# Expert 0's tokens stay on chip: gating copies their rows into the token tiles

## The chip, the core and the metric

The kernel runs on one core of a Trainium2 chip. Five engines take their instructions each in its own order and wait for one another with semaphores: TensorE (matrix products and transposes), VectorE, ScalarE, GpSimd, and SyncE, whose queue SP issues nearly all transfers here. The metric is the device time of one launch in microseconds. A profiled execution gives, beside its own time, a trace of every instruction.

## The reference

The model embeds 32 rows of 256 tokens, adds an attention block with random features, and adds a two-level mixture of experts. What matters here is the second part, with E1 = 8 outer experts, S1 = 16 slots each, E2 = 4 inner experts and groups of 64 tokens:

```
xg      = l2norm(layernorm(h)) * scale * gamma_in      # by groups of 64 tokens
logits1 = einsum('bGgd,esd->bGges', xg, l2norm(slots1) * scale)
disp1   = softmax over the tokens of a group;  comb1 = softmax over all 128 slots
slots   = einsum('bGgd,bGges->bGesd', xg, disp1)
yn      = l2norm(slots) * scale * gamma2               # 128 slots of 192 values per group
# for each outer expert k, on its 16 slots of every group:
means   = mean of yn over the slots of each inner group
se2     = l2norm(einsum('bGkmd,kdf->bGkmf', means, w_slot2)) * scale
logits2 = einsum('bGksd,bGkemd->bGksem', yn, se2)      # two softmaxes: disp2, comb2
slots2  = einsum('bGksd,bGksem->bGkemd', yn, disp2)
o       = (v * gelu(gate)) @ w2 + b2,   v, gate = split(slots2 @ w1 + b1)
out2    = einsum(o, comb2);   out = einsum(out2, comb1)
```

So an outer expert needs, of every group, its own 16 rows of `yn`, and its weights `w_slot2[k]`, `w1[k]` and `w2[k]`. All arithmetic is in 32-bit floats; the exact product of two of them is put together from parts ("hi" and "lo") that the engines round and subtract.

## The kernel before

The program is a chain of blocks: `encode`, `attend` (attention and, at its end, the gating of the experts' first level), `experts`, `combine`. All engines meet at the end of a block.

Gating (the last part of `attend`) goes in 16 steps, one for a pair of batch rows. A step computes logits, both softmaxes and the slots. VectorE's `yn_` (L910) scales the slots and puts them into one of two buffers `yn[i % 2]`, which lie in attention's tile `qp[i % 2]`: partition = expert and slot (8 x 16), free = batch, group and value (8 x 192). SP's `store_gates` (L564 to L569) stores the token weights to `combT_d` and the slots to `yn_d` in DRAM, and signals `s_yn[i % 2]`. VectorE waits for that signal before it writes the same buffer two steps later. At the end of the block SP waits for all stores (L575 to L578).

`experts` starts with a stretch for expert 0 alone, in the order of the list `ALONE`; then comes the same stretch for expert k+1 laid between the products of expert k (`BOTH`), seven times, and the last expert's products alone. The lists hold names of steps, and each engine runs its own share of every step in that order:

- `load_front(f)` on SP (L1291 to L1312) loads the token rows of expert f from `yn_d` into `yk`, 16 tiles of 128 rows, 192 values and a second copy of the last 64 (two transfers for each half of the tiles, `s_yk[0]` and `s_yk[1]`), between them the slot weights `w_slot2[f]` into `ws`, and then b1. For expert 0 the first part is only four tiles.
- `turn_slots` i on TensorE (L1425) turns tiles 2i and 2i+1; ScalarE evacuates them (L1802); `means` on VectorE (L1622) sums them, ScalarE rounds the sums (L1819) and GpSimd subtracts (L1937).
- `split_ws` rounds the slot weights on ScalarE (L1809) and subtracts on GpSimd (L1929), which gives `wsh` and `wsl`; `stack_ws` copies a half of the one into the other on ScalarE (L1813).
- `inner` r on TensorE (L1439 to L1443) is the product of the means with the slot weights: ten matmuls of 384 columns. It needs `stack_ws` and the means of its rows. `var`, `scale`, `turn_inner`, `logits` and so on follow it.
- `up` (L1540 to L1544) and `down` (L1560) are the products with `w1` and `w2`. `split_w1` rounds and subtracts `w1` on ScalarE (L1798) and GpSimd (L1923).

Each partition has a long tile `arena` whose front the expert stage uses for `yk`, `ykT`, `ws` and others. Before the change it exists only after `attend`: attention's own tiles lie in the same place until then.

## Time and profile before

| | |
|---|---|
| Median of 3 runs | 1507.83 us (1506.47 to 1508.27) |
| Profiled execution: its own time | 1508.2 us |
| Profiled execution: span of its instructions | 1506.3 us |
| Busy share of TensorE, VectorE, ScalarE, GpSimd | 86%, 61%, 49%, 32% |
| Mean granted clock of TensorE | 0.969 of 2.4 GHz |

The span is the time from the first instruction to the last. "PE" is TensorE's matmuls, "PEld" its weight loads, "DVE" VectorE, "ACT" ScalarE, "POOL" GpSimd, "SPq" SyncE's queue. The clock is given as a share of full speed: 1.00 is 2.4 GHz and 0.50 is 1.2 GHz. A shown wait names what ended it, as the profile infers it.

### The profile page before, as it was taken

Reading aid. Unit: us, or ns where it says so; the run is one execution under the profiler, and the core shown is the slowest. Engines: PE = TensorE matmul, PEld = TensorE weight load, DVE = VectorE, ACT = ScalarE, POOL = GpSimd, SP = SyncE. Lnnn points to the kernel's source line nnn. Section 1 sums busy time; section 2 is a strip of 40 time slices with the busy share of each in tenths; the row PEclk is TensorE's granted clock in tenths of the full one; section 3 lists DMA queues with packets and bytes.
Section 4 is the critical chain, followed back from the end, with each engine's and each line's share of the span. In section 5 each row is a group of like instructions: output and inputs, shape, how many; then the busy total and the mean of one; then the engine's idle time right before and its main releaser. Section 6 shows DMA issues by size and latency. Waiting matters only on the chain. (4 is left out here: it accounts for less than half of the span.)

```text
span 1506.3 us, 27245 instructions
## 1 busy us (share of the span) xinstructions
PE 1300.5 (86%) x9592; PEld 1075.6 (71%) x9592; DVE 923.9 (61%) x1864; ACT 737.1 (49%) x1536; POOL 476.0 (32%) x383
## 2 busy tenths in 40 slices
PE   4389999999979974799999999999999999998745
PEld 2266666666657754689888888888898888897633
DVE  7727677767778882845656557556565475562234
ACT  5366555655627762464554544544646445453100
POOL 2603344334442221342242332332423333322100
PEclk9999999999999995999999999999999999999977
DMA  2000000000003435052642632625436226237697
GB/s 40 0 1 22 15 19 23 22 12 22 23 29 127 152 151 149 15 143 76 151 125 78 185 84 79 187 73 138 137 84 185 85 76 184 83 115 215 205 294 251
DMA packets 168296, 152.73 MB, mean 101 GB/s; under 512 B 26449, under 2 KB 162738, under 8 KB 168210
## 3 DMA queue, kind: packets, MB, share of 16 engines
q1 hardware_dynamic: 163858, 145.30, 33.1%
q10 hardware_dynamic: 4352, 6.29, 1.1%
q8 instruction: 53, 0.87, 0.3%
q14 instruction: 33, 0.27, 0.1%
HBM read 97.03 MB, written 41.94 MB: 92 GB/s over the span
## 5 line engine op out<-in xcount | busy, mean ns | idle before, releaser
L1923 POOL TENSOR_TENSOR x_w1l<-x_w1r,x_w1h 128x1024 fp32r<-128x1024 f32 x64 | 152.5, 2383 | 246.7 <-ACT x_w1h L1798 246.7
L1869 ACT ACTIVATE x_gl<-pair,x_b1T 128x512 f32<-128x512 f32 x128 | 87.9, 687 | 234.2 <-PE pair L1544 234.0
L1722 DVE SCALAR_TENSOR_TENSOR x_av<-pair,x_b1T,x_gl 128x512 f32<-128x512 f32 x128 | 95.9, 749 | 154.5 <-ACT x_gl L1869 153.9
L1560 PE MATMUL pair<-x_w2r,x_av 128*128 128x192 f32 x1024 | 177.8, 327 | 6.9 <-DVE x_av L1722 6.3
L1560 PEld LDWEIGHTS pair<-x_w2r,x_av 128*128 128x128 f32 x1024 | 166.6, 190 | 9.6 <-DVE x_av L1722 8.0
L1540 PE MATMUL pair<-x_sAh,x_w1h 128*128 128x512 f32 x256 | 111.3, 435 | 11.3 <-POOL x_w1l L1923 8.6
L828 DVE RECIPROCAL a_rden<-a_den 96x512 f32<-96x512 f32 x32 | 107.0, 3343 | 2.7 <-ACT a_den L980 2.7
L1541 PE MATMUL pair<-x_sAl,x_w1h 128*128 128x512 f32 x256 | 101.2, 395 | 0.0
L1543 PE MATMUL pair<-x_sB,x_w1h 128*128 128x512 f32 x256 | 101.0, 394 | 0.0
L1542 PE MATMUL pair<-x_sAh,x_w1l 128*128 128x512 f32 x256 | 100.9, 394 | 0.0
L1544 PE MATMUL pair<-x_sB,x_w1l 128*128 128x512 f32 x256 | 100.6, 393 | 0.0
L1622 DVE TENSOR_REDUCE arena<-arena 128x128 f32<-128x512 f32 x64 | 67.2, 1093 | 23.3 <-ACT arena L1802 23.3
L609 PE MATMUL pair<-a_fs,rfs 64*128 64x512 f32 x192 | 52.8, 627 | 29.8 <-ACT a_fs L938 29.8
L1502 PE MATMUL pair<-arena 128*128 128x128 f32 x512 | 66.3, 278 | 7.4 <-ACT arena L1846 7.4
L1502 PEld LDWEIGHTS pair<-arena 128*128 128x128 f32 x512 | 62.0, 191 | 10.6 <-ACT arena L1846 9.8
L1952 POOL TENSOR_TENSOR x_exd<-x_exd,x_rzi 128x512 f32<-128x512 f32 x32 | 33.3, 1040 | 114.0 <-DVE x_rzi L1693 114.0
L938 ACT ACTIVATE a_fs<-pair,cst 128x1024 f32<-128x1024 f32 x48 | 53.3, 1110 | 30.5 <-PE pair L600 30.5
L1798 ACT ACTIVATE x_w1h<-x_w1r 128x1024 fp32r<-128x1024 f32 x64 | 67.2, 1049 | 0.0
L951 ACT ACTIVATE a_kp<-pair 128x1024 f32<-128x1024 f32 x48 | 49.0, 1021 | 33.3 <-PE pair L623 31.9
L1463 PE MATMUL pair<-arena 128*128 128x128 f32 x512 | 64.0, 279 | 0.9 <-issue 0.9
L1094 POOL TENSOR_SCALAR a_xc<-a_h,a_mv,a_f 128x192 f32<-128x192 f32 x64 | 63.6, 1007 | 1.7
L1540 PEld LDWEIGHTS pair<-x_sAh,x_w1h 128*128 128x128 f32 x256 | 48.4, 189 | 22.0 <-POOL x_w1l L1923 8.1
(239 smaller groups left out, 3097.9 us busy)
## 6 DMA issues: line engine op xcount, KB each, us to landing
x_w1r<-in_L_ffn_w SPq DMA_DIRECT2D x64, 256.0 KB, 3.2
x_w1r<-in_L_ffn_w SPq DMA_DIRECT2D x128, 128.0 KB, 3.1
yn_d<-a_qp SPq DMA_DIRECT2D x16, 768.0 KB, 3.4
x_w2r<-in_L_ffn_w SPq DMA_DIRECT2D x32, 384.0 KB, 3.3
x_oS<-x_os SPq DMA_DIRECT2D x128, 96.0 KB, 2.2
c_o2b<-o_d SPq DMA_DIRECT2D x16, 768.0 KB, 10.3
arena<-yn_d SPq DMA_DIRECT2D x14, 768.0 KB, 6.9
h_d<-a_h SPq DMA_DIRECT2D x16, 384.0 KB, 2.4
```

What stands on the lines that cost most here:

```text
L828: v.reciprocal(rden[:, b, :], den[:, b, :]).then_inc(o_rcp, 1)
L1502: ins = mm(bank[slots2_bank(k, i)][:, j * P:(j + 1) * P], yk[:, 4 * q + j, c * P:(c + 1) * P], dm[:, 4 * q + j, :], start=True, stop=True)
L1540: mm(out, wh[:, 0, c, cols], sAh[:, e, :], start=True, stop=False)
L1541: mm(out, wh[:, 0, c, cols], sAl[:, e, :], start=False, stop=False)
L1542: mm(out, wl[:, 0, c, cols], sAh[:, e, :], start=False, stop=False)
L1543: mm(out, wh[:, 1, c, cols], sB[:, e, :], start=False, stop=False)
L1544: ins = mm(out, wl[:, 1, c, cols], sB[:, e, :], start=False, stop=True)
L1560: ins = mm(out, av[:, (NHC * e + h) % (NHC + 2), cols], w2r[e % 2][:, h, :], start=h == 0, stop=h == NHC - 1)
L1622: ins = v.reduce_sum(mT[:, c, r * P:(r + 1) * P].rearrange("p (m q) -> p m q", q=2 * GQ), ykT[:, c, 512 * r:512 * (r + 1)].rearrange("p (m ...
L1722: v.scalar_tensor_tensor(av[:, n % (NHC + 2), :], bank[n % 2][:, :], b1T[:, c:c + 1], gl[n % 2][:, :], ALU.add, ALU.mult).then_inc(u_act, 1)
L1869: f_(gl[n % 2][:, :], bank[2 + n % 2][:, :], ACT.Gelu_apprx_tanh, bias=b1T[:, c:c + 1]).then_inc(u_gl, 1)
L1923: p.tensor_tensor(w1l[j % 2][:, :, :, :].rearrange("p a c n -> p (a c n)"), w1r[j % 2][:, :, :, :].rearrange("p a c n -> p (a c n)"), w1h[ ...
```

## The change

Four things are done.

1. After each store to `yn_d`, `store_gates` issues two more transfers, from the sixteen partitions of expert 0 in `yn[i % 2]` straight into tile i of `yk` (named `first` there): 128 rows of 192 values, and again their last 64 values. The three transfers of a step signal one semaphore, 48 a step. Ahead of the first copy SP waits for attention's last products, because the place was `eT`.
2. The slot weights of expert 0 are loaded by SP after attention's last store of `h2`, ahead of the first gating step.
3. The end of the gating block does not wait for the stores of `yn_d` any more. TensorE waits for the copies of the first 14 tiles before `turn_slots` 0 and of the last two before `turn_slots` 7; SP waits for all of them before it loads expert 1.
4. In `load_front` of experts 1 to 7 the slot weights come ahead of both halves of the tiles. `split_ws` leads `ALONE`, and on GpSimd it is two instructions, the second half of the rows first, so that `stack_ws` waits only for that. `inner` waits for both.

So that the new targets exist during attention, `arena` is allocated first, attention's `eT`, `et`, `z` and several constants and tiles are placed in it, and the small gating tiles `lc`, `ld`, `cT` and `dT` go into free parts of `qp`.

```diff
@@ store_gates, in attend
             sp.wait_ge(sl_y, 2 * i + 2)
             sp.dma_start(g["yn_d"].rearrange("t e s b q d -> t (e s) (b q d)")[i], yn[i % 2]).then_inc(s_yn[i % 2], 16)
+            if i == 0:
+                sp.wait_ge(v_mm, NI)
+                sp.wait_ge(qk_mm, NC_ * NI)
+            rows = yn[i % 2][0:NS, :].rearrange("s (x d) -> s x d", d=D)
+            sp.dma_start(first[:, i, 0:D], rows[:, :, :]).then_inc(s_yn[i % 2], 16)
+            sp.dma_start(first[:, i, D:2 * P], rows[:, :, P:D]).then_inc(s_yn[i % 2], 16)
 
         for n in range(NI):
             store_h2(n)
+        ws = g["arena"][:, NB * P:NB * P + 2 * E2 * D].rearrange("p (c n) -> p c n", c=2)
+        sp.dma_start(ws[:, 0, :], g["w_slot2"][0, 0:P, :]).then_inc(g["ws_loaded"], 16)
+        for r in two:
+            sp.dma_start(ws[r * (D - P):(r + 1) * (D - P), 1, :], g["w_slot2"][0, P:D, :]).then_inc(g["ws_loaded"], 16)
         for i in range(NI):
             store_gates(i)
         for u in two:
             sp.wait_ge(s_h2[u], 16 * NI // 2)
             sp.wait_ge(s_cT[u], 16 * NI // 2)
-            sp.wait_ge(s_yn[u], 16 * NI // 2)
@@ yn_, on VectorE
             if b == 0 and i >= 2:
-                dve.wait_ge(s_yn[i % 2], 16 * (i // 2))
+                dve.wait_ge(s_yn[i % 2], 48 * (i // 2))
@@ ALONE
-    ("turn_slots", 0), ("turn_slots", 1), ("split_ws", 0), ("means", 0), ("turn_slots", 2), ("stack_ws", 0), ("turn_slots", 3), ("inner", 0), ("means", 1),
+    ("split_ws", 0), ("turn_slots", 0), ("turn_slots", 1), ("turn_slots", 2), ("means", 0), ("stack_ws", 0), ("turn_slots", 3), ("inner", 0), ("means", 1),
@@ load_front, in experts
-            src = g["yn_d"].rearrange("t e s b q d -> e (s b q) t d")[f]
-            half = FIRST_TILES if isinstance(f, int) and f == 0 else TE // 2
-            for h, tiles in enumerate((slice(0, half), slice(half, TE))):
-                sp.dma_start(yk[:, tiles, 0:D], src[:, tiles, :]).then_inc(s_yk[h], 16)
-                sp.dma_start(yk[:, tiles, D:D + DB], src[:, tiles, P:D]).then_inc(s_yk[h], 16)
-                if h == 0:
-                    if exists(f - 1):
-                        sp.wait_ge(ws_lo, 1)
-                        sp.wait_ge(ws_lo, f)
-                    sp.dma_start(ws[:, 0, :], g["w_slot2"][f, 0:P, :]).then_inc(s_ws, 16)
-                    for r in two:
-                        sp.dma_start(ws[r * DB:(r + 1) * DB, 1, :], g["w_slot2"][f, P:D, :]).then_inc(s_ws, 16)
+            if isinstance(f, int) and f == 1:
+                for u in two:
+                    sp.wait_ge(g["yn_stored"][u], 48 * NB // 4)
+            if not (isinstance(f, int) and f == 0):
+                sp.wait_ge(ws_lo, 1)
+                sp.wait_ge(ws_lo, 2 * f)
+                sp.dma_start(ws[:, 0, :], g["w_slot2"][f, 0:P, :]).then_inc(s_ws, 16)
+                for r in two:
+                    sp.dma_start(ws[r * DB:(r + 1) * DB, 1, :], g["w_slot2"][f, P:D, :]).then_inc(s_ws, 16)
+                src = g["yn_d"].rearrange("t e s b q d -> e (s b q) t d")[f]
+                for h in two:
+                    tiles = slice(h * TE // 2, (h + 1) * TE // 2)
+                    sp.dma_start(yk[:, tiles, 0:D], src[:, tiles, :]).then_inc(s_yk[h], 16)
+                    sp.dma_start(yk[:, tiles, D:D + DB], src[:, tiles, P:D]).then_inc(s_yk[h], 16)
@@ turn_slots, on TensorE
             if i == 0:
-                pe.wait_ge(s_yk[0], 32 * f + 32)
+                if k is None:
+                    for u in two:
+                        pe.wait_ge(g["yn_stored"][u], 48 * (NB // 4 - 1))
+                else:
+                    pe.wait_ge(s_yk[0], 32 * f)
...
-            if i == (FIRST_TILES // 2 if k is None else 4):
-                pe.wait_ge(s_yk[1], 32 * f + 32)
+            if i == 4 and k is not None:
+                pe.wait_ge(s_yk[1], 32 * f)
+            if i == 7 and k is None:
+                for u in two:
+                    pe.wait_ge(g["yn_stored"][u], 48 * (NB // 4))
@@ inner, on TensorE
                 pe.wait_ge(ws_hi, 2 * f + 2)
+                pe.wait_ge(ws_lo, 2 * f + 2)
@@ split_ws, on GpSimd
-            p.tensor_tensor(wsl[:, :, :].rearrange("p c n -> p (c n)"), ws[:, :, :].rearrange("p c n -> p (c n)"),
-                            wsh[:, :, :].rearrange("p c n -> p (c n)").bitcast(F32), ALU.subtract).then_inc(ws_lo, 1)
+            for c in (1, 0):
+                p.tensor_tensor(wsl[:, c, :], ws[:, c, :], wsh[:, c, :].bitcast(F32), ALU.subtract).then_inc(ws_lo, 1)
@@ placement, in build
+        arena = sb("arena", [P, ARENA])
+        eT = arena[:, 0:NB * P].rearrange("p (b n) -> p b n", b=NB)
+        et = arena[:, NB * P:NB * (P + R * 64)].rearrange("p (b r u) -> p b r u", b=NB, r=R)
...
-    cT = [sb(f"cT{i}", [P, 2, S]) for i in two]
-    dT = [sb(f"dT{i}", [P, 4, P]) for i in two]
+    cT = [t[:, QY + 8 * P:QY + 12 * P].rearrange("p (b s) -> p b s", b=2) for t in qf]
+    dT = [t[:, QY:QY + 4 * P].rearrange("p (t n) -> p t n", t=4) for t in qf]
```

SP's queue from gating's last step to the first loads of `experts`. Before, `a_qp` holds the slots, L1298 and L1299 load tokens, and L1304 and L1306 slot weights:

```order
L567 DMA combT_d<-a_cT 128x2x256
L569 DMA yn_d<-a_qp 128x1536
L117 UNCONDITIONAL_BRANCH
L1289 UNCONDITIONAL_BRANCH
L1298 DMA arena<-yn_d 128x4x192
L1299 DMA arena<-yn_d 128x4x64
L1304 DMA arena<-in_L_ffn_w_slot 128x768
L1306 DMA arena<-in_L_ffn_w_slot 64x768 x2
L1298 DMA arena<-yn_d 128x12x192
L1299 DMA arena<-yn_d 128x12x64
L1312 DMA x_b1r<-in_L_ffn_b 32x128
L1326 DMA x_w1r<-in_L_ffn_w 128x2x256
```

And after the change, where L576 and L577 are the new copies and L1324, L1338 and L1340 load b1 and w1:

```order
L569 DMA combT_d<-a_qp 128x2x256
L571 DMA yn_d<-a_qp 128x1536
L576 DMA arena<-a_qp 128x1x192
L577 DMA arena<-a_qp 128x1x64
L118 UNCONDITIONAL_BRANCH
L1299 UNCONDITIONAL_BRANCH
L1324 DMA x_b1r<-in_L_ffn_b 32x128
L1338 DMA x_w1r<-in_L_ffn_w 128x2x256
L1340 DMA x_w1r<-in_L_ffn_w 64x2x256 x2
```

The four token loads and three weight loads of expert 0 are gone from behind the block's end, and two copies stand ahead of it.

ScalarE at the same place, before. L1802 evacuates turned tiles, L1809 is `split_ws`, L1819 rounds means, L1813 is `stack_ws`:

```order
L117 UNCONDITIONAL_BRANCH
L1789 UNCONDITIONAL_BRANCH
L1802 ACTIVATE arena<-pair 128x2x256 x2
L1809 ACTIVATE x_wsh<-arena 128x1536
L1819 ACTIVATE x_mh<-arena 128x256
L1802 ACTIVATE arena<-pair 128x2x256
L1813 ACTIVATE x_wsh<-x_wsl 64x768
L1802 ACTIVATE arena<-pair 128x2x256
```

And after, with L1829 for `split_ws`, L1822 for the evacuations, L1839 for the means and L1833 for `stack_ws`:

```order
L118 UNCONDITIONAL_BRANCH
L1809 UNCONDITIONAL_BRANCH
L1829 ACTIVATE x_wsh<-arena 128x1536
L1822 ACTIVATE arena<-pair 128x2x256 x3
L1839 ACTIVATE x_mh<-arena 128x256
L1833 ACTIVATE x_wsh<-x_wsl 64x768
L1822 ACTIVATE arena<-pair 128x2x256
```

The rounding of the weights has moved ahead of all evacuations, and the means' rounding behind the third.

SP's loads of expert 1, before:

```order
L1298 DMA arena<-yn_d 128x8x192
L1299 DMA arena<-yn_d 128x8x64
L1304 DMA arena<-in_L_ffn_w_slot 128x768
L1306 DMA arena<-in_L_ffn_w_slot 64x768 x2
L1298 DMA arena<-yn_d 128x8x192
L1299 DMA arena<-yn_d 128x8x64
L1312 DMA x_b1r<-in_L_ffn_b 32x128
```

And after, where L1311 and L1313 load the weights and L1317 and L1318 the tokens:

```order
L1311 DMA arena<-in_L_ffn_w_slot 128x768
L1313 DMA arena<-in_L_ffn_w_slot 64x768 x2
L1317 DMA arena<-yn_d 128x8x192
L1318 DMA arena<-yn_d 128x8x64
L1317 DMA arena<-yn_d 128x8x192
L1318 DMA arena<-yn_d 128x8x64
```

The weights have moved from between the two halves of the tiles to ahead of them.

## Rows read from the trace of the kernel before

**Rows 1.** Waits of 571 to 600 us: engine, line, releaser: us, times, longest.

```profile
PE pair L1425 <- DMA arena<-yn_d: 22.9, 2, 15.0
```

**Rows 2.** Timeline: start us, us, engine, line, operation, count, idle before.

```profile
563.33 0.35 SPq L569 DMA_DIRECT2D yn_d<-a_qp  x1
...
567.12 0.38 SPq L1298 DMA_DIRECT2D arena<-yn_d  x1
...
567.60 1.76 DVE L1613 MEMSET arena<- 64x2048 f32 x1 [4.30 <-PEq L117]
...
571.04 1.97 PE L1425 MATMUL pair<-cst,arena 128*128 128x128 f32 x8 [15.01 <-DMA arena<-yn_d]
...
573.67 2.02 DVE L1622 TENSOR_REDUCE arena<-arena 128x128 f32<-128x512 f32 x2 [4.16 <-ACT arena L1802]
...
576.40 1.48 ACT L1809 ACTIVATE x_wsh<-arena 128x1536 fp32r<-128x1536 f32 x1 [2.76 <-DMA arena<-in_L_ffn_w_slot]
...
577.79 0.40 ACT L1819 ACTIVATE x_mh<-arena 128x256 fp32r<-128x256 f32 x1
...
577.96 3.42 POOL L1929 TENSOR_TENSOR x_wsl<-arena,x_wsh 128x1536 fp32r<-128x1536 f32 x1 [16.10 <-ACT x_wsh L1809]
...
580.86 1.97 PE L1425 MATMUL pair<-cst,arena 128*128 128x128 f32 x8 [7.85 <-DMA arena<-yn_d]
...
581.34 0.73 POOL L1937 TENSOR_TENSOR x_ml<-arena,x_mh 128x256 fp32r<-128x256 f32 x1
...
582.63 0.84 ACT L1813 ACTIVATE x_wsh<-x_wsl 64x768 fp32r<-64x768 f32 x1
...
583.52 0.69 PE L1439 MATMUL pair<-x_wsh,x_mh 128*128 128x384 f32 x1 [0.70 <-ACT x_wsh L1813]
```

**Rows 3.** Two lines of SP: ns min/median/max, first and last start.

```profile
L569 SPq DMA_DIRECT2D yn_d<-a_qp x16: 350/351/351, 458.3 to 563.3; - x16
...
L578 SPq EVENT_SEMAPHORE  x1: 28/28/28, 566.6 to 566.6; - x1
```

**Rows 4.** DMA issues of 567 to 568.5: size, us to landing.

```profile
arena<-yn_d SPq DMA_DIRECT2D x1, 384.0 KB, 3.4
...
arena<-yn_d SPq DMA_DIRECT2D x1, 128.0 KB, 3.4
```

**Rows 5.** Timeline of VectorE in gating: two uses of one slot buffer.

```profile
456.91 1.40 DVE L910 SCALAR_TENSOR_TENSOR a_qp<-a_fs,a_sr,g2r 128x192 f32<-128x192 f32 x4
...
468.69 1.08 DVE L910 SCALAR_TENSOR_TENSOR a_qp<-a_va,a_sr,g2r 128x192 f32<-128x192 f32 x3
```

**Rows 6.** Timeline at the start of experts 1, 2 and 4.

```profile
648.19 0.60 PE L1425 MATMUL pair<-cst,arena 128*128 128x128 f32 x4
...
648.64 1.49 ACT L1809 ACTIVATE x_wsh<-arena 128x1536 fp32r<-128x1536 f32 x1 [1.83 <-DMA arena<-in_L_ffn_w_slot]
...
656.10 0.50 PE L1540 MATMUL pair<-x_sAh,x_w1h 128*128 128x512 f32 x1 [0.95 <-POOL x_w1l L1923]
...
750.14 0.60 PE L1425 MATMUL pair<-cst,arena 128*128 128x128 f32 x4
...
750.94 1.49 ACT L1809 ACTIVATE x_wsh<-arena 128x1536 fp32r<-128x1536 f32 x1 [0.76 <-DMA arena<-in_L_ffn_w_slot]
...
947.14 1.20 SPq L1306 DMA_DIRECT2D arena<-in_L_ffn_w_slot  x2
...
954.77 0.60 PE L1425 MATMUL pair<-cst,arena 128*128 128x128 f32 x4
```

**Rows 7.** DMA issues of 943 to 950: the two weight loads' landing.

```profile
arena<-in_L_ffn_w_slot SPq DMA_DIRECT2D x2, 192.0 KB, 5.1
```

**Rows 8.** Stretches: length, PE busy (count), granted clock, DMA share, GB/s.

```profile
583.50:587.00 3.50, 3.48 (x11) 0.50 0.97 294
...
592.00:595.00 3.00, 3.00 (x10) 0.50 0.00 0
...
601.00:603.00 2.00, 2.00 (x19) 0.98 0.04 8
```

More of the change, by code:

```diff
@@ L101, in build @@
         bank = [pair[i // 2][:, 512 * (i % 2):512 * (i % 2) + 512] for i in range(8)]
+        arena = sb("arena", [P, ARENA])
+        eT = arena[:, 0:NB * P].rearrange("p (b n) -> p b n", b=NB)
+        et = arena[:, NB * P:NB * (P + R * 64)].rearrange("p (b r u) -> p b r u", b=NB, r=R)
+        z = arena[:, NB * (P + R * 64):NB * (P + R * 64 + R * U)].rearrange("p (b r u) -> p b r u", b=NB, r=R)
+        rest = arena[:, NB * (P + R * 64 + R * U):ARENA]
+        wv, gam, bet, gin, g2r = (rest[:, D * i:D * (i + 1)] for i in range(5))
+        wqk = rest[:, 5 * D:5 * D + 2 * NC_ * P].rearrange("p (c g n) -> p c g n", c=NC_, g=2)
+        spare = rest[:, 5 * D + 2 * NC_ * P:]
+        ws_loaded = sem("ws_loaded")
+        yn_stored = [sem(f"yn_stored{i}") for i in range(2)]
         with ExitStack() as cw:
-            wqk = sb("wqk", [P, NC_, 2, P], c=cw)
-            wv = sb("wv", [P, D], c=cw)
             rfs = sb("rfs", [P, 2, M], c=cw)
@@ L107, in build @@
             phiT = sb("phiT", [F, 2, P], c=cw)
-            gam = sb("gam", [P, D], c=cw)
-            bet = sb("bet", [P, D], c=cw)
-            gin = sb("gin", [P, D], c=cw)
-            g2r = sb("g2r", [P, D], c=cw)
-            z = sb("z", [P, NB, R, U], c=cw)
-            et = sb("et", [P, NB, R, 64], c=cw)
-            eT = sb("eT", [P, NB, P], c=cw)
             with ExitStack() as c0:
@@ L118, in build @@
                 attend(nc, c1, lambda n: sem("at_" + n), lambda n, s, dt=F32: sb("a_" + n, s, dt, c1), bank, locals())
-        arena = sb("arena", [P, ARENA])
         late = sem("late")
@@ L483, in attend @@
     fs = [sb(f"fs{c}", [P, R, 2, 256]) for c in range(NC_)]
-    kp = sb("kp", [P, 4, H, M])
+    kp = g["spare"][:, 0:4 * H * M].rearrange("p (t h m) -> p t h m", t=4, h=H)
     qp = [sb(f"qp{i}", [P, NC_, 2, R, 2, P]) for i in two]
-    va = sb("va", [P, R, 2, 4, 64])
+    va = g["spare"][:, 4 * H * M:4 * H * M + R * 512].rearrange("p (r b t d) -> p r b t d", r=R, b=2, t=4)
     kvT = sb("kvT", [P, 2, KT])
@@ L504, in attend @@
     xn = sb("xn", [P, NB, R, XW])
-    lc = sb("lc", [P, 4, P])
-    ld = sb("ld", [P, 4, P])
+    qf = [t[:, :, :, :, :, :].rearrange("p c g r b n -> p (c g r b n)") for t in qp]
+    QY = 2 * GQ * D
+    lc, ld = (t[:, QY + 4 * P:QY + 8 * P].rearrange("p (t n) -> p t n", t=4) for t in qf)
     mx = sb("mx", [P, 4])
     md = sb("md", [P, 2, GQ])
-    cT = [sb(f"cT{i}", [P, 2, S]) for i in two]
-    dT = [sb(f"dT{i}", [P, 4, P]) for i in two]
+    cT = [t[:, QY + 8 * P:QY + 12 * P].rearrange("p (b s) -> p b s", b=2) for t in qf]
+    dT = [t[:, QY:QY + 4 * P].rearrange("p (t n) -> p t n", t=4) for t in qf]
     ssq = sb("ssq", [P, 2, GQ])
@@ L519, in attend @@
     xnT = [fs[i][0:F, :, :, :].rearrange("p r a n -> p (r a n)") for i in two]
+    first = eT[:, :, :].rearrange("p (t u) n -> p t (u n)", u=2)
     yn = [qp[i][:, :, :, :, :, :].rearrange("p c g r b n -> p (c g r b n)")[:, 0:2 * GQ * D] for i in two]
@@ L534, in attend @@
     sl_cp, sl_y = [sem(f"sl_copied{b}") for b in two], sem("sl_y")
-    s_cT, s_yn = [sem(f"combT_stored{i}") for i in two], [sem(f"yn_stored{i}") for i in two]
+    s_cT, s_yn = [sem(f"combT_stored{i}") for i in two], g["yn_stored"]
     block = ctx.enter_context(nc.Block())
@@ L1199, in experts @@
     yk = front(P, 1, TE, D + DB)[:, 0]
+    ws = front(P, 1, 2, E2 * D)[:, 0]
     ykT = front(P, 1, 2, TE * P)[:, 0]
     mT = front(P, 1, 2, ROWS)[:, 0]
-    ws = front(P, 1, 2, E2 * D)[:, 0]
     wsh, wsl = (sb(n, [P, 2, E2 * D], F32R) for n in ("wsh", "wsl"))
@@ L1240, in experts @@
     s_zero = sem("b1_cleared")
-    s_ws, s_b1, s_b2 = sem("ws_loaded"), sem("b1_loaded"), sem("b2_loaded")
+    s_ws, s_b1, s_b2 = g["ws_loaded"], sem("b1_loaded"), sem("b2_loaded")
     s_yk = [sem(f"yk_loaded{h}") for h in two]
@@ L1263, in experts @@
     S2_BANKS = (2, 5, 6, 3)
-    FIRST_TILES = 4
     def slots_bank(k, i):
@@ L1811, in stack_ws @@
         def stack_ws(f):
-            act.wait_ge(ws_lo, f + 1)
+            act.wait_ge(ws_lo, 2 * f + 1)
             f_(wsh[DB:P, 1, :], wsl[DB:P, 1, :].bitcast(F32), ACT.Copy).then_inc(ws_hi, 1)
```

## The prediction

> **What bounds the kernel now.** I began with the list of waits around the place where gating ends and the first expert begins, because the diff works there. TensorE waits twice for token tiles that come back from `yn_d`, 22.9 us in all [rows 1]; and the SP queue, before it may leave gating's block, waits until 566.6 for the store of `yn_d` that left at 563.33 [rows 2, 3]. In the timeline ScalarE waits 2.76 us for the slot weights [rows 2]. The waiting is real work lost: for those 20 us no engine has anything else to do.
>
> The timeline of the same stretch says in which order the pieces come [rows 2]. The last store of slots leaves at 563.33. SP waits for its landing, all engines meet at the block's end, SP issues its first load at 567.12 and VectorE its first instruction at 567.60. TensorE turns the first four tiles at 571.04. The slot weights, queued behind them, are split on ScalarE at 576.40 and on GpSimd from 577.96; the other twelve tiles come at 580.86; and the first product of the expert's weights, `inner(0)` at L1439, starts at 583.52. Two chains end almost together there: the late tiles at 580.86 + 1.97 = 582.83, and the weights at 582.63 + 0.84 = 583.47. Taking away one alone would give little; the change takes away both.
>
> Then I looked for what could use up the gain later: the loads of the tiles and weights of experts 1 to 7, whose order in SP's queue the change also alters [rows 6, 7], the buffer whose reuse the new copies could delay [rows 5], and TensorE's clock [rows 8].
>
> **The end of gating.** SP no longer waits for the store. It issues two copies after it. The same kind of issue takes 0.38 us (567.12) and about 0.5 with its gap, so SP is free at about 563.33 + 0.43 + 0.43 + 0.5 = 564.7. Before, SP's wait ended at 566.6, its next issue came 0.5 later (567.12) and VectorE 1.0 later (567.60) [rows 2, 3]. The same distances give SP at 565.2 and the other engines at about 565.7. This is 1.9 us by itself. The copies of the last pair land 3.4 us after issue at the latest if I take the rows of the nearest kind (four tiles of 768-byte runs, 384 KB; the same in 256-byte runs, 128 KB [rows 4]; a copy moves a quarter of either): at 564.2 + 3.4 = 567.6. From above I take the late tiles of before, 13.7 us from SP's first load to their use (567.12 to 580.86 [rows 2]): 578. Only the eighth turn needs them, and it stands behind `inner(1)` in the order, some 15 us after `inner(0)` begins. So neither end costs anything.
>
> **The new start of expert 0.** The order is now split, turns. Each step with its duration from [rows 2]:
> - ScalarE rounds the weights (`split_ws`), 1.48 us: 565.7 to 567.2. They were loaded at gating's start, so nothing is waited for.
> - GpSimd's difference, 3.42 us for 1536 columns, becomes two instructions of 768. Between 0.73 us for 256 columns and 3.42 for 1536 the cost is 2.1 ns a column and 0.19 us a piece, so 1.80 each: 567.3 to 569.1 and to 570.9. The split in two costs 0.2 us.
> - TensorE turns tiles from 565.7, 0.98 us a pair of tiles at the low clock. ScalarE evacuates them once the rounding is over, so that VectorE's sum can start at about 568.5 (bounds: 2.63 us after the first turn as before, 568.3, and 2.63 us after the rounding, 569.8). Its two instructions take 2.02: 570.5.
> - ScalarE rounds the means, 0.40: 571.0. It then copies the stacked half (`stack_ws`), 0.84: 571.9. GpSimd's difference of the means, 0.73, runs from 571.0 to 571.8.
> - `inner(0)` starts at 571.9 to 572.0 instead of 583.52: 11.6 us earlier.
>
> Three steps (both halves and the means on GpSimd; the sum on VectorE; `stack_ws`) end within a microsecond, so an error in one moves the result by about that. VectorE's clearing of 1.76 us, which is unchanged, lies at 565.7 to 567.5, before its sum. The third evacuation stands just after `stack_ws` as before, hence the second sum starts as far behind `inner(0)` as before. From here on each instruction waits for other instructions only. The first loads that SP issues here, b1 and w1, need no longer queue behind the tiles and weights (2 MB and 0.75 MB by their shapes) and come earlier than their users. So the shift should last.
>
> **Experts 1 to 7.** SP now issues the weights first, then the eight early tiles. The bytes ahead of the tiles' end are the bytes that were ahead of the weights' end, so I expect the tiles to land when the weights landed before. ScalarE took the weights at 648.64 after a wait, and TensorE needs the tiles at 648.19: 0.45 us are lost at expert 1. In exchange the weights come early, and the 0.95 us that TensorE waits for GpSimd at 656.10, whose cause is the late split, go. Expert 2: 750.94 against 750.14, 0.8 lost. At expert 4 the last weight issue is at about 947.8 and lands 5.1 later, 952.9, and the turn is at 954.77: 1.9 us to spare [rows 6, 7]. The others are alike. Sum: 0.45 - 0.95 + 0.8 = +0.3 us; GpSimd's eight divided instructions lie beside a TensorE that does not wait for them, 0 to 1.4 us (eight times 0.2), taken as 0.
>
> **Gating's copies.** Thirty-two copies of 96 and 32 KB are added. VectorE must wait for them before it writes the buffer again. It ends a buffer at 456.91 + 1.40 = 458.31 and begins it again at 468.69 [rows 5]: 10.4 us. The copies are issued by about 459.7 and land by 463.1 at 3.4 us, 5.6 us early. SP needs some 2 us of issue in a period of 7.0 (sixteen stores from 458.3 to 563.3 [rows 3]). Cost 0; if the cover is gone, each microsecond over counts 14 times. At the start one wait for attention's last products of `eT` and `wqk` is met already, since they stand ahead of all of gating in TensorE's order. The 768 KB of weights go at the start of gating, where nothing else is loaded. Moving attention's tiles changes no instruction, order or size: 0.
>
> The Trainium skill speaks against this edit (SBUF — State Buffer, "Door 1: The DMA port swizzle"): a transfer's bandwidth follows the number of SBUF ports that its partitions reach, and sixteen neighbouring partitions reach four of sixteen. As an estimate from that page, a copy's 96 KB through a quarter of 436 GB/s take 0.9 us rather than 0.2, which stays below the 5.6 us found above; no row here has such a source, and the sum by it would be the same.
>
> **The sum.** Profiled execution 1508.2: minus 11.6, plus 0.3, is 1496.9. It lay 0.4 above the median of 1507.83, so I predict 1496.5.
>
> **The rivals.**
> 1. *The clock comes back earlier.* TensorE idles for 15.0 us before 571.04 [rows 2], its clock falls to the lower level (0.50, 1.2 GHz), and the first two weight products run there: 11 matmuls in 3.48 us, 0.32 each; at 601 to 603 it is at 0.98 [rows 8]. Now there are more than 3 us of turns close ahead of `inner(0)`, where a wait of 7.85 lay before [rows 2]. If both products of ten matmuls run at the upper level, where each matmul takes half, each saves 1.6: 1493.3. Against it: the sequence after `inner(0)` is unchanged, and the clock was low again at the second product, 0.50 at 592 to 595. By the Trainium skill (TensorE: Matmul & The Clock Gate, "Part 1: The HAM clock gate") an array that was idle starts at half clock and gets the full one once it has been kept busy; the fall agrees with the rows, and by its rule the gain would be this rival's.
> 2. *The tiles of experts 1 to 7 come late.* Their small runs could land 1.5 us after the time at which the weights landed. Expert 1 and 2 lose 1.5 more each, the experts with slack 1.9 nothing or, if that slack is less than the one I saw, 0.5 each: about 5 us, 1501.6. For it: TensorE is never idle there, so nothing absorbs it. Against: equal bytes in one queue.
> 3. *Gating is paced by the copies* (slower than before). If two copies from sixteen partitions need over 9 us to land, VectorE waits in each of 14 reuses. From 0.8 us of excess on the gain is gone; with 2 us it is 1496.5 + 28 = 1524. For it: the late tiles took over 10 us behind a full queue. Against: a pair of batches brings 1.15 MB in 7.0 us (768 KB of slots, 256 KB of gates and 128 KB of copies), 164 GB/s, and at 583.5 to 587 the engines moved 294 [rows 8].
> 4. *Nothing arrives.* The expert's start is held by something that the waits do not show, such as code that must first come to an engine, or the shift is lost at a later load: 1507.8. Against: VectorE started 0.5 us after SP, with nothing of the kind.
>
> **Chances.** Forecast 0.68, its own range 1494.5 to 1499; rival 1 0.12; rival 2 0.12; rival 3 0.04; rival 4 0.04. Leaving out both last and the edges of the first two gives 1492.8 to 1501.5. A change of under 0.2% (3.0 us) cannot be told from none here. All of forecast, 1 and 2 lie beyond it: faster 0.92, same 0.04, slower 0.04.
>
> **What would show it.** Right: the first expert's rounding of the weights some 2 us after the last store is issued, without a DMA wait; the first product of L1439's step at about 572; TensorE's first stall for `yn_d` gone; the start of up-projection of expert 0 some 11.5 us earlier; TensorE waiting under 1 us for tiles at experts 1 and 2 and not after. Wrong: VectorE waiting for a DMA at the slots' scaling in gating; a late barrier; TensorE waiting at each expert's first turn; or another level of the clock between 566 and 590.

## The result: 7 us faster by the medians, where 11.3 were forecast

| kernel | median, us | runs | its profiled execution | span |
|---|---|---|---|---|
| before | 1507.94 (1504.30 to 1512.73) | 10 | 1508.2 | 1506.3 |
| changed | 1500.84 (1493.78 to 1502.61) | 10 | 1501.13 | 1499.4 |

The ratio is 0.9941, 95% interval 0.9922 to 0.996: between 6.0 and 11.8 us faster. It agrees with the means, 1499.2 and 1508.1 us, which lie 8.9 us apart; the medians lie 7.1 apart. The forecast of 1496.5 lies below the median by 4.3 us; the range, 1492.8 to 1501.5, holds it. The forecast 11.3 us lie just inside the interval, so the times alone do not show that something was missed. The traces do, and the account below goes by them.

The timeline of the changed kernel around the end of gating answers [rows 2] (columns as there):

```profile
569.11 0.36 SPq L571 DMA_DIRECT2D yn_d<-a_qp  x1
569.51 0.56 SPq L576 DMA_DIRECT2D arena<-a_qp  x1
570.11 1.25 SPq L577 DMA_DIRECT2D arena<-a_qp  x1
572.02 1.49 ACT L1829 ACTIVATE x_wsh<-arena 128x1536 fp32r<-128x1536 f32 x1 [5.47 <-PEq L118]
...
572.19 3.82 PE L1444 MATMUL pair<-cst,arena 128*128 128x128 f32 x16 [10.57 <-DMA yn_d<-a_qp]
572.49 1.76 DVE L1633 MEMSET arena<- 64x2048 f32 x1 [3.41 <-PEq L118]
...
573.59 3.58 POOL L1950 TENSOR_TENSOR x_wsl<-arena,x_wsh 128x768 fp32r<-128x768 f32 x2 [5.95 <-ACT x_wsh L1829]
...
574.80 2.02 DVE L1642 TENSOR_REDUCE arena<-arena 128x128 f32<-128x512 f32 x2 [0.40 <-ACT arena L1822]
...
576.86 0.42 ACT L1839 ACTIVATE x_mh<-arena 128x256 fp32r<-128x256 f32 x1 [1.06 <-DVE arena L1642]
577.30 0.84 ACT L1833 ACTIVATE x_wsh<-x_wsl 64x768 fp32r<-64x768 f32 x1
...
578.22 0.66 PE L1459 MATMUL pair<-x_wsh,x_mh 128*128 128x384 f32 x1 [2.21 <-ACT x_wsh L1833]
...
632.05 0.35 SPq L1311 DMA_DIRECT2D arena<-in_L_ffn_w_slot  x1
```

Read it from its first row. The last slot store leaves at 569.11, in [rows 2] at 563.33: gating ends 5.8 us late. From that store to `inner(0)` it takes 578.22 - 569.11 = 9.1 us, before 20.2. So the part of the change that was meant to bring something brought 11.1 us, and gating, which was forecast to cost nothing, took 5.8 back. The rest of the kernel adds to it: from `inner(0)` to the first load of expert 1 it takes 53.8 us (632.05 - 578.22) instead of 55.8 (639.29 - 583.52), and from there to the end of the span 867.3 instead of 867.0. In sum 5.8 - 11.1 - 1.9 + 0.3 = -6.9, the difference of the spans.

The row of L1444 names a store to `yn_d` as what ended TensorE's wait. That is the profile's inference and not the cause. The turns begin 3.1 us after the last store, as in comb_first below (567.80 after 564.71), where the profile names the meeting of the engines.

Where gating loses is in two views. The list of waits of ScalarE from 450 to 572 us (engine, line, releaser: us in total, times, longest), first the one row of the kernel before that belongs to the same step, then two of the changed kernel:

```profile
ACT a_cT L1017 <- PE pair L734: 22.1, 15, 2.2
...
ACT a_qp L1028 <- DMA combT_d<-a_qp: 20.9, 10, 3.1
ACT a_qp L1028 <- PE pair L745: 7.8, 5, 2.2
```

and the timeline of SP over one step of the kernel before, then of SP and of that line of ScalarE in the changed one:

```profile
523.93 0.35 SPq L569 DMA_DIRECT2D yn_d<-a_qp  x1
524.32 0.43 SPq L567 DMA_DIRECT2D combT_d<-a_cT  x1
...
520.20 0.36 SPq L571 DMA_DIRECT2D yn_d<-a_qp  x1
520.59 0.56 SPq L576 DMA_DIRECT2D arena<-a_qp  x1
521.19 1.24 SPq L577 DMA_DIRECT2D arena<-a_qp  x1
522.48 0.61 SPq L569 DMA_DIRECT2D combT_d<-a_qp  x1
...
527.16 0.60 ACT L1028 ACTIVATE a_qp<-pair 128x512 f32<-128x512 f32 x1 [2.71 <-DMA combT_d<-a_qp]
```

ScalarE writes the token weights `cT` of a step (L1028) into one of two buffers and must wait until SP's store of `combT_d` has read what stood there. Before, that store followed the slot store at once: 524.32 behind 523.93. Now two copies stand between them in the same queue, 0.56 and 1.24 us of issue, and it leaves 2.3 us after the slot store instead of 0.4. ScalarE waits for it ten times, where before all fifteen waits of that line were for TensorE. A step takes 7.29 us in the kernel before, until the last two, which are shorter. In the changed kernel the four longest waits, 2.22 to 3.10 us, are each followed by a late slot store. The step after the wait shown takes 8.16 us; the others take 7.67, 7.74 and, near the end, 6.25 instead of 5.32.

That is only part. The sixteen slot stores (L571) begin at 461.43, before at 458.33, so 3.1 us are gone before the first copy exists; the fifteen steps behind it take 107.7 us instead of 105.0, which is the other 2.7. The stretches of TensorE before the first store (length, busy and count, granted clock, DMA share, GB/s), first of the kernel before:

```profile
430.00:433.00 3.00, 1.03 (x6) 1.00 0.00 0
433.00:436.00 3.00, 1.89 (x16) 1.00 0.00 0
436.00:439.00 3.00, 3.00 (x19) 1.00 0.02 5
439.00:442.00 3.00, 1.73 (x13) 1.00 0.36 134
```

then of the changed kernel:

```profile
433.00:436.00 3.00, 2.54 (x13) 0.58 0.00 0
436.00:439.00 3.00, 2.35 (x11) 0.50 0.03 5
439.00:442.00 3.00, 3.00 (x10) 0.50 0.72 211
442.00:445.00 3.00, 3.00 (x15) 0.71 0.69 183
```

The column to read is the clock. It falls from 2.4 to 1.2 GHz at about 434 in the changed kernel and not in the one before, after TensorE had been idle for 2.41 us, until 432, in both. The same sixteen logit matmuls take 3.79 us instead of 2.05:

```profile
435.52 2.05 PE L720 MATMUL pair<-phiT,a_fs 96*128 96x128 f32 x16 [1.11 <-ACT a_fs L1011]
...
436.65 3.79 PE L731 MATMUL pair<-phiT,a_fs 96*128 96x128 f32 x16 [1.11 <-ACT a_fs L1022]
```

The next four take 3.62 instead of 1.88. Whether this is the change's doing or luck of one execution is what half of the experiments are about.

### The profile page after: what moved, and what is told of

Same layout as the page of the kernel before. It is cut to its first block and busy times, and to the rows that moved or that the text cites. A ratio compares the mean times of both kernels' runs of the same rounds, so it can differ in the third digit from the quotient of the medians.

```text
span 1499.4 us, 27294 instructions
## 1 busy us (share of the span) xinstructions
PE 1305.5 (87%) x9592; PEld 1077.5 (72%) x9592; DVE 924.1 (62%) x1864; ACT 736.5 (49%) x1536; POOL 477.9 (32%) x391
## 5 line engine op out<-in xcount | busy, mean ns | idle before, releaser
L1562 PE MATMUL pair<-x_sAh,x_w1l 128*128 128x512 f32 x256 | 101.2, 395 | 0.0
L962 ACT ACTIVATE arena<-pair 128x1024 f32<-128x1024 f32 x48 | 49.0, 1022 | 33.2 <-PE pair L634 31.8
```

What stands on the lines that cost most here:

```text
L1562: mm(out, wl[:, 0, c, cols], sAh[:, e, :], start=False, stop=False)
```

## The experiments

Four questions: does the late `combT_d` store pace gating, or the copies' traffic? Does the start of gating lose to TensorE's clock, or to the weights' transfer? Does this fall of the clock belong to the change, or does it come and go? And what is still to be had at the end of gating? Each kernel was profiled once, and its times are compared with runs of the kernel before taken beside it, whose median was 1507.87, 1507.55 or 1508.34 us.

**comb_first.** The changed kernel with one thing moved: the next step's token weights are stored ahead of this step's slots and copies. (The wait ahead of the first turn also asks for 15 tiles instead of 14. It holds nothing up: the turns start with the meeting of the engines.)

```diff
+        def store_comb(i):
             sp.wait_ge(c_exp, i + 1)
             sp.dma_start(... combT_d ...[i], cT[i % 2][:, :, :]).then_inc(s_cT[i % 2], 16)
         def store_gates(i):
+            if i == 0:
+                store_comb(0)
+            if i + 1 < NI:
+                store_comb(i + 1)
             sp.wait_ge(sl_y, 2 * i + 2)
```

> The changed kernel, with the store of the next step's token weights (combT_d) issued ahead of this step's slot store and copies instead of behind them. Theory Q (in SP's queue the copies push that store back by about 1.8 us, and ScalarE, which waits for its landing before it writes the buffer again, paces gating): no wait of ScalarE for combT_d, gating steps of 7.29 us again, last slot store at 563.3 instead of 569.1, median 5 to 7 us below the changed kernel's 1500.8, so about 1495. Rival T (the copies' traffic itself, from sixteen partitions, slows gating): order does not matter, last slot store at about 569, time 1500 to 1502.

Measured 1497.64 us (1494.27 to 1499.29, 6 runs), ratio 0.9928 [0.9908, 0.9948], beside 1507.87 for the kernel before. ScalarE's waits over the same stretch, against the two rows of the changed kernel above:

```profile
ACT a_qp L1034 <- PE pair L751: 22.0, 15, 2.2
```

No wait for a DMA is left at that line. The stores run from 459.68 to 564.71, 105.0 us for fifteen steps as before; the 2.7 us are back. That is Theory Q's mechanism, but not its marks: the last store was to leave at 563.3 and the median to be 5 to 7 us below the changed kernel's; it is 3.2 below, and the intervals of the two ratios overlap, so the times alone do not tell these kernels apart. What is not back is 1.4 us before the first store: the clock was 0.50 from 434 to 440.5 here too.

**before_comb_first.** The same move in the kernel before, where nothing stands between the two stores.

> The kernel before with the same earlier store of the token weights and nothing else. Theory Q: ScalarE did not wait for that store there, so nothing changes: last slot store at 563.3, time within 0.2% of the kernel before. Rival: the order alone shortens a step (ScalarE's 0.6 us of token weights wait for something unseen); then several us faster than before.

1507.86 us (1502.03 to 1512.38, 10 runs), ratio 1.0007 [0.999, 1.0024]; stores from 458.4 to 563.4. The move by itself is worth nothing: what it repairs in comb_first is the change's own damage.

**copies_twice.** comb_first with two more copies of the same rows in each of the first twelve steps, into memory that nobody reads.

```diff
+            if i < TWINS:
+                sp.dma_start(twin[:, i, 0:D], rows[:, :, :]).then_inc(s_yn[i % 2], 16)
+                sp.dma_start(twin[:, i, D:2 * P], rows[:, :, P:D]).then_inc(s_yn[i % 2], 16)
```

> The first of these kernels (token weights stored first) with the two copies of each of the first twelve gating steps issued a second time, to a spare place of the same shape. Theory Q: SP then issues for some 4.6 us in a step of 7.3 and the slot buffer still has time, so the step stays at 7.29 and the time at 1495, within 1.5 us of that kernel. Rival T: 24 more copies cost gating another 5 us or more, last slot store at 569 or later, time over 1500.

1494.43 us (1492.83 to 1498.15, 4 runs), ratio 0.9909 [0.9886, 0.9933]. Fifteen steps take 105.0 us (462.33 to 567.36) with the copies doubled in twelve of them. Neither their bytes nor the 1.8 us more of SP's issue a step pace gating, as long as the token weights are stored first. Its first store was the latest of all, 462.3, and its clock was low from about 431 to 444: the start varies with the clock and not with the copies. The median is 3.2 us below comb_first's, where it was to be within 1.5. No saving was to be expected from more copies, so a difference of 3 us between two medians of four and six runs is not yet an effect.

**weights_early.** The other half alone: expert 0's weights are loaded during gating and the tiles lie in the front block, but there are no copies on chip, the tiles of expert 0 come from `yn_d` behind gating as before, and the block's end waits for the slot stores again. The new order of the loads of experts 1 to 7 and the new start of `ALONE` stay.

```diff
-            sp.dma_start(first[:, i, 0:D], rows[:, :, :]).then_inc(s_yn[i % 2], 16)
-            sp.dma_start(first[:, i, D:2 * P], rows[:, :, P:D]).then_inc(s_yn[i % 2], 16)
```

> The changed kernel without the copies: expert 0's tiles are loaded from yn_d behind the end of gating as before the change, and the end of gating waits for the last slot store again; the slot weights are still loaded at gating's start and rounded first. Theory Q: gating ends at 563.3. The late tiles no longer queue behind 768 KB of weights and come some 2 to 3 us sooner than 580.9, so inner(0) starts at 580 to 581.5 instead of 583.5 (changed kernel 578.2); with the gain of 0.5 to 1 us at experts 1 and 2: 1503 to 1505. Rival: the late tiles alone set the start and gain nothing from the weights' absence: inner(0) at 583, time 1507.

1503.18 us (1498.49 to 1509.15, 10 runs), ratio 0.9969 [0.9951, 0.9987]. No ScalarE wait for a DMA, fifteen steps in 105.05 us, but the first store at 459.8: the 1.4 us at the start are there without a single copy. `inner(0)` starts at 582.3, 1.2 us earlier than in [rows 2] although gating ended 1.5 late; 580 to 581.5 had been expected. By the medians this kernel gains 4.7 us and comb_first 10.2. Of the 4.7 the trace gives the early weights and the new start of `ALONE` 2.7, the shorter way from the last slot store to `inner(0)` (17.4 us instead of 20.2); the rest comes later and was not traced to a cause.

**placement_only.** The kernel before with the new places of the tiles in memory and with `split_ws` in two instructions on GpSimd, the weights neither early nor reordered.

> The kernel before with the changed kernel's places in memory (attention's tiles in the front block, lc, ld, cT and dT in the qp buffers), the split of ws in two halves and the wait of inner for its low part; no copies on chip, the weights of expert 0 loaded behind gating, the old order of expert 0. Theory P (the fall of the clock at 434 comes with the places, since five kernels with them show it and two without do not): clock 0.50 from 434 to about 440 or later, the first slot store at 459.7 to 461.4, the last at 564.8 to 566.4, inner(0) 1.4 to 3 us later than before's 583.5, median 1508.5 to 1511. Rival E (it needs the early load of the weights, or it is chance from kernel to kernel): clock 1.00 at 434 to 440, first store 458.3 to 458.5, the median that of before.

1508.94 us (1504.05 to 1512.51, 11 runs), ratio 1.0002 [0.9988, 1.0016] beside 1508.34. The profiled execution shows the fall, its stretches of TensorE:

```profile
430.00:433.00 3.00, 0.95 (x3) 0.78 0.00 0
433.00:436.00 3.00, 3.00 (x13) 0.50 0.00 0
436.00:439.00 3.00, 1.89 (x9) 0.50 0.00 0
```

Its first store is at 461.10 and its last at 566.11, 2.8 us later than in [rows 3], and `inner(0)` at 585.5 is 2.0 later. Theory P's marks are met (the clock falls at 432 already, not at 434), its median of 1508.5 to 1511 at the lower end. But the time does not differ from that of before: the interval goes from 1.8 us faster to 2.4 us slower, which leaves room for most of P's loss and for none. The early weights are acquitted: they are not in this kernel, and where they are, their transfer starts at 439, five us after the fall.

**before_start_fill.** The kernel before with 21 matmuls of 128 columns whose result nobody reads, where TensorE is idle around 430 and 435.

```diff
+        def fill(k):
+            for _ in range(k):
+                mm(bank[3][:, 0:P], ident, ident, start=True, stop=True)
...
             if A:
                 KV(n)
+            else:
+                fill(14)
             if B:
                 PROJ(m, 1)
...
         XNT(0)
+        fill(7)
         LOG(0)
```

> The kernel before with the 21 fillers at gating's start (14 between the last two output projections, 7 ahead of the first logits) and nothing else. Theory C1 (the fall of TensorE's clock at 434 belongs to the changed kernels: the kernel before keeps 1.00 there without help): nothing to gain, the first slot store stays at 458.3 to 458.6 and the median within 1.5 us of before's. Rival C2 (the fall comes and goes from execution to execution in every kernel, and the profile of before only happened to show none): the profile looks the same, but the median of the runs falls by 1.5 to 3 us and they scatter less.

1503.94 us (1501.41 to 1506.74, 11 runs), ratio 0.9972 [0.996, 0.9984]: 4.4 us faster by the medians, 2.4 to 6.0 by the interval, with a standard deviation of 1.5 us instead of 2.2. Its profile shows nothing gained (first store 458.65, last 563.69, as in [rows 3]), because the profiled execution of before had no fall to begin with. That is what C2 forecast, with a gain larger than its 1.5 to 3 us: many executions of the kernel before would lose time to a low clock which its profile happens not to show. The single profile can't show this, so it is argued and not shown. The mean granted clock of each run points the same way, if loosely: of before's runs the one of 1512.13 us had 0.964, the one of 1504.11 had 0.970, but the one of 1504.89 had 0.964 too; of the changed kernel's the one of 1502.61 had 0.966 and that of 1493.78 had 0.973.

**after_start_fill.** The changed kernel with the same 21 fillers.

> The changed kernel as it is, with the same 21 fillers as in start_fill at gating's start and nothing else. Theory C: the clock stays at 1.00 between 433 and 444 (in the changed kernel 0.50 from 433.8 to 443.5), the first slot store is issued at 458.4 instead of 461.4, and the time falls by 3.0 us, to about 1497.8; the 2.7 us that the 15 further steps lose to the late weight store (108 us instead of 105) stay. Rival W: the first store stays within 0.5 us of 461.4. Rival S: the first steps come earlier, but the steps catch up in any case and the last store stays at 569.

1494.22 us (1492.57 to 1495.94, 6 runs), ratio 0.9902 [0.9883, 0.9921]. The same stretches as above:

```profile
430.00:433.00 3.00, 3.00 (x28) 1.00 0.03 5
433.00:436.00 3.00, 3.00 (x26) 1.00 0.00 0
436.00:439.00 3.00, 3.00 (x24) 1.00 0.00 0
439.00:442.00 3.00, 2.17 (x14) 1.00 0.75 225
```

The clock holds, although DMA traffic is as high as in the changed kernel from 439 on, and the first store leaves at 458.62: the 3.1 us were the clock. In all five kernels with these fillers it stays at 1.00 there and the first store leaves between 458.6 and 458.9. The steps behind take 106.35 us; ScalarE waits for `combT_d` 12 times, 22.5 us. So the copies' cost, 1.4 us here, 2.7 in the changed kernel, also varies with the execution. The time fell by more than the 3.0 us expected, 6.6 by the medians and 1.8 to 10 by the two intervals combined.

**act_last.** comb_first, with the last step's narrow copy issued by ScalarE beside SP.

```diff
+            if i + 1 < NI:
                 sp.dma_start(first[:, i, D:2 * P], rows[:, :, P:D]).then_inc(s_yn[i % 2], 16)
...
+        act.wait_ge(sl_y, 2 * NI)
+        act.dma_start(first[:, NI - 1, D:2 * P], ...[:, :, P:D]).then_inc(s_yn[(NI - 1) % 2], 16)
```

> The kernel of comb_first, in which the last step's narrow copy (192 B pieces) is issued by ScalarE, after VectorE's last slots, and not by SyncE, so that the two issues lie beside each other. Theory I (the issue time of SyncE at the end of gating counts): in comb_first SyncE issues 0.36, 0.55 and 1.26 us from 564.71 to 566.96 and the barrier comes at 567.6; without the last issue the two sets end at about 566.1, so inner(0) of expert 0 stands at about 572.9 instead of 573.8 and the time is 0.9 us under comb_first's, about 1496.7. Rival L (the landing of the copies decides, not their issue): nothing moves, inner(0) stays at 573.8.

1493.34 us (1489.94 to 1496.29, 6 runs), ratio 0.9894 [0.9872, 0.9915]. The timeline around the last store:

```profile
566.08 0.36 SPq L577 DMA_DIRECT2D yn_d<-a_qp  x1
566.08 0.68 ACTq L1072 DMA_DIRECT2D arena<-a_qp  x1
566.47 0.55 SPq L582 DMA_DIRECT2D arena<-a_qp  x1
567.71 1.49 ACT L1839 ACTIVATE x_wsh<-arena 128x1536 fp32r<-128x1536 f32 x1 [4.22 <-PEq L118]
```

ScalarE starts the weights 1.6 us after the last store, in the changed kernel 2.9; `inner(0)` follows the last store by 7.8 us, in comb_first by 9.1. (The narrow copy's pieces are of 256 B; the expectation has them wrong.) In the trace Theory I holds with 1.3 us for the forecast 0.9: the issue counted, not the landing. The median is 4.3 us below comb_first's, and the two ratios with their intervals combined give 0.7 to 9.5 us; 1.3 lie inside, and the rest of the 4.3 has no mark in the trace. The absolute mark, 573.92, did not move, as this execution's start was 1.3 us later than comb_first's (first store at 461.02).

**start_fill.** act_last with the 21 fillers.

> act_last with 21 more matmuls of 128 columns whose result nobody reads: 14 on TensorE between the last two output projections of attention (idle from 429.7 to 432.1) and 7 between gating's first transposes and its first logits (idle for 1.1 us at 435). Theory C (the us lost before the first slot store is TensorE's clock): in comb_first the granted clock is 0.50 from 434 to 440.5, in the kernel before 1.00, with the same instructions; with the gaps filled it stays at 1.00, the first logits take 2.05 us and not 3.78, and the first slot store is issued at 458.3 to 458.5 instead of 459.7. Every later mark is 1.3 us earlier, about 1495.4. Rival W (the loss is the traffic of expert 0's weights, or the tiles' new places): the clock may stay at 1.00 but the first slot store stays at 459.7, the time at act_last's.

1491.00 us (1486.79 to 1492.05, 6 runs), ratio 0.9874 [0.9854, 0.9895], the fastest kernel of the study. First store 458.77, last 563.79, where before's was at 563.33, and `inner(0)` at 571.64: 11.9 us before [rows 2]'s 583.52. With the copies' cost, the clock's fall and the last issue on SP all gone, the step stands 0.3 us from where the prediction put it, 571.95.

**both_fill.** start_fill with 72 more fillers at the end of gating.

```diff
+            if i + 1 == NI:
+                pe.wait_ge(d_exp, NI)
+                fill(8)
             SLOTS(i, 0)
...
+        fill(34)
+        pe.wait_ge(sl_y, 2 * NI - 1)
+        fill(30)
```

> start_fill with fillers at the end of gating as well: 8 matmuls before the last step's first slots, 34 behind its last ones and 30 more after the next to last half of the slots is normalised, so that TensorE has work from 554.5 to about 566 instead of idle 9.7 us. Theory H (TensorE comes to the transposes and inner(0) of expert 0 at the low clock only because it idled before them): the clock is 1.00 at 567, the 16 transposes L1450 take about 2.0 us and not 3.82, the ten matmuls from 573.84 take 0.34 us each and not 0.52, load_front(1) comes 2 to 3 us earlier than in start_fill. Rival N: the wait after the transposes (2.2 us for the rounding of ws) hides them, and the 5 us idle behind inner(0) takes the clock down again anyway; at most 1 us, or a loss of up to 4 us if the clock is low and the fillers themselves run past the barrier.

1496.88 us (1493.58 to 1498.77, 6 runs), ratio 0.9922 [0.9902, 0.9942]: 5.9 slower than start_fill. The timeline of TensorE shows each filler as two records, and I had counted the time of one:

```profile
557.32 14.56 PE L694 MATMUL pair<-cst 128*128 128x128 f32 x128
572.35 1.07 PE L1467 MATMUL pair<-cst,arena 128*128 128x128 f32 x8 [0.48 <-PEq L118]
```

64 fillers took 14.56 us, 0.23 each, and held up the meeting of the engines until 572. The transposes behind it did run at the upper clock, 8 in 1.07 us instead of 1.9.

**short_fill.** The same with 4, 17 and 12 fillers.

> both_fill with the fillers at the end of gating counted by what each took there, 0.21 us at the full clock (two records of 0.106): 4 before the last slots, 17 behind them (3.6 us) and 12 behind the next to last normalising (2.5 us), so that they end at about 565, ahead of the barrier at 565.4. Theory H: the clock is 1.00 at 566, inner(0) at 571.4 with its ten matmuls 0.34 us each and not 0.52; load_front(1) 2 us earlier than start_fill's, median about 1489. Rival N (both_fill showed it: from inner(0) to the first yn_d load of expert 1 it took 55.9 us, start_fill 55.2, though both_fill had the clock at 1.00 before): what the clock gives in the transposes the 2.2 to 2.8 us wait for ws and x_ml takes back, and the clock falls in the gaps behind inner(0) anyway: within 1 us of start_fill, median 1490 to 1492.

1491.82 us (1487.44 to 1495.20, 5 runs), ratio 0.989 [0.9869, 0.9912]: no faster than start_fill. The timeline of TensorE:

```profile
565.78 1.07 PE L1467 MATMUL pair<-cst,arena 128*128 128x128 f32 x8 [1.14 <-PEq L118]
...
567.63 1.14 PE L1467 MATMUL pair<-cst,arena 128*128 128x128 f32 x8 [0.79 <-ACT arena L1845]
...
571.60 0.66 PE L1482 MATMUL pair<-x_wsh,x_mh 128*128 128x384 f32 x1 [2.82 <-POOL x_ml L1980]
```

The transposes are done 0.65 us earlier than at the low clock, `inner(0)` starts at 571.60 as in start_fill (571.64), since GpSimd's difference of the means sets it; and by then the clock is low again (0.66 for the first of its matmuls). Rival N.

## Why the prediction came out as it did

**The end of gating and the start of expert 0** (forecast: `inner(0)` 11.6 us earlier): the mechanism was right. Counted from the last slot store it is 11.1. The half microsecond is in the issue of the copies, for which I had taken 0.43 us each from [rows 2]; they take 0.56 and 1.25. act_last takes the longer one off SP and gets 12.35 (20.19 less 7.84). The steps between came as worked out: the rounding 1.49, GpSimd's halves 1.8 each, the sum 2.02, and `stack_ws` with 0.84 last. The start of the up-projection of expert 0, forecast 11.5 us earlier, came 7.2 earlier (636.30 for 643.53).

**Gating's copies** (forecast: 0): this step failed. The term was put at nothing and cost 2.7 us in the profiled execution. I looked for one buffer whose reuse the copies delay, the slot buffer [rows 5], and for the traffic; both were as I said, VectorE waits for no transfer. But I did not list what is queued behind the copies on SP. It is the store of the token weights, and ScalarE has little slack for its buffer. The issue on SP, put at some 2 us a step, was 2.8 (0.36 + 0.56 + 1.25 + 0.61). The third rival named the copies' landing and VectorE as the place where gating could be paced; the place was their issue, and ScalarE. That sixteen neighbouring partitions reach four of sixteen ports, as the Trainium skill has it (SBUF — State Buffer, "Door 1: The DMA port swizzle"), was weighed there with an estimate of 0.9 us a copy. The copies of 96 KB landed 4.0 us after issue (median), the stores of 768 KB issued just ahead of them 3.3; no run here shows how much of that is the ports. It did not pace gating: with the copies doubled fifteen steps took 105.0 us, as without.

**TensorE's clock at gating's start** was not in the sum, neither as a cost nor as a width. In the profiles it explains 3.1 of the 5.8 us by which gating ended late. How much of the gap to the forecast in the medians it explains stays open: the fillers made the kernel before faster too. With fillers in both, the change as it stands is worth 1503.94 to 1494.22, ratios of 0.9972 and 0.9902 to the kernel before, a quotient of 0.9930, with the two intervals combined 7 to 14 us: nothing more precise.

**Rival 1** (the clock returns earlier, up to 3.2 us): in part. From `inner(0)` to expert 1's first load the profiled execution gained 1.9 us. The first product still ran at 0.50. The second began at the upper clock (its second matmul took 0.34 us, those from 587.20 on 0.52), then the clock was 0.50 from 587 to 590 and full from 591 to 600. In the kernel before it was 0.50 from 591 to 601, of which [rows 8] shows a part. By the Trainium skill (TensorE: Matmul & The Clock Gate, "Part 1: The HAM clock gate") an array once idle comes back to the full clock after it is kept busy. The traces agree: the clock rose behind the first product and the turns that follow it, at about 584 in the changed kernel and at 587 in the one before. But comb_first, with the same code there, had 0.50 from 580.5 to 590.5 and took 55.6 us from `inner(0)` to expert 1's first load, against 53.8 in the changed kernel and 53.7 in start_fill: it is a matter of the execution.

**Experts 1 to 7** (forecast +0.3): from expert 1's first load to the end of the span it took 867.0 us before and 867.3 after. That this is just the forecast is luck: over the other profiled kernels the same stretch took 859.4 to 866.8 us, and before_comb_first, whose move is worth nothing, 862.5. So a term of 0.3 us can't be read from it. What can be read is the period from expert 4 to 7, which is 101.0 to 101.2 us in every profiled kernel, with either order of the loads: the order costs nothing there. **Rival 2** fell with that: TensorE waited for `yn_d` once, 0.4 us (in comb_first 1.6). **Rival 4** fell as well.

In the profiled execution, then, the terms are: 11.3 us forecast, less 2.7 for ScalarE's wait behind the copies, less 3.1 for the clock at gating's start, less 0.5 for the last issue, plus 1.9 for the clock behind `inner(0)`, which makes 6.9. On the medians it is 11.3 forecast, 10.2 for comb_first (7.8 to 13.9 by its ratio) and 7.1 for the changed kernel (6.0 to 11.8).

**What stays open.** Eight profiled executions without fillers split cleanly: the six with the new places show the fall, at 431 to 434, the two with the old do not; and yet no loss of placement_only shows over 11 runs. Each kernel was profiled once, so this can be chance, or the places may shift when the clock falls rather than whether it does. Nor is it shown why the fillers give 4.4 us in the kernel before, more than the 1.4 to 3.1 us that a fall at that place cost in most profiles; copies_twice, whose first store came at 462.3, lost 4.0 there. The old order of experts 1 to 7's loads was not tried on the changed kernel.

## What to carry to other kernels

When an edit adds transfers to a queue, list what stands behind them in that queue and whose buffer that frees; the buffer that the new transfer itself reads is the easy half. A transfer which an engine is waiting for goes ahead of those that only have to arrive by the end, and the last issue before all engines meet is worth moving to an engine that is idle. And when a profile's mark is off by a few us, look at the granted clock in that stretch before looking for a cause in the edit: compare it in the profiles, and the time in many runs.

## What the runs showed of the hardware

The issue of a copy of 16 partitions on SP took 0.56 us for pieces of 768 B and 1.25 us for pieces of 256 B, against 0.36 for the store of 128 partitions; the same narrow copy took 0.68 us when ScalarE issued it. With one idle gap of 2.4 us, until 432, the clock fell from 1.00 to 0.50 between 431 and 434 in six profiled kernels and not in two; a second gap, of 1.1 us, comes only behind the fall. 21 unused matmuls laid into the two gaps made the runs of the kernel before 4.4 us faster. An f32 matmul of 128 by 128 shows as two records, and in a row of such matmuls each took 0.23 to 0.25 us at the upper clock.
